# First section's rows sent chunk by chunk to fixed rooms per expert, and the output bias added by TensorE

**Profiler page.** The page is one execution under the profiler, slowest core; times in us unless marked ns, Lnnn a source line. Parts: engine busy times, 40 slices in busy tenths (PEclk is TensorE's granted clock), DMA queues, the critical chain, the costliest instruction groups (busy, mean ns, idle before and its releaser), DMA issues. The chain is left out here.

```text
span 881.3 us, 17449 instructions
## 1 busy us (share of the span) xinstructions
PE 829.1 (94%) x5286; PEld 464.4 (53%) x5287; DVE 637.6 (72%) x1735; ACT 488.2 (55%) x740; POOL 342.7 (39%) x464
## 2 busy tenths in 40 slices
PE   7999899999999999999999999899997899999944
PEld 3565434443444344444444343489664688888833
DVE  7458899999999999999999995257776122226665
ACT  3443467666766676567666766656623344444543
POOL 5443211221122112211221122276477777656773
PEclk9999999999999999999999999999899899999987
DMA  8699356558654664485425500126122666557857
GB/s 263 218 260 235 107 73 80 108 107 145 88 103 79 98 110 85 106 138 74 54 35 59 74 1 26 64 82 215 37 103 104 203 190 183 176 175 224 268 209 244
DMA packets 90443, 114.62 MB, mean 130 GB/s; under 512 B 9232, under 2 KB 70928, under 8 KB 90384
## 3 DMA queue, kind: packets, MB, share of 16 engines
q1 hardware_dynamic: 74176, 85.22, 45.5%
q0 software_dynamic: 7680, 21.11, 6.5%
q10 hardware_dynamic: 8528, 7.50, 2.7%
HBM read 62.74 MB, written 50.66 MB: 129 GB/s over the span
## 5 line engine op out<-in xcount | busy, mean ns | idle before, releaser
L760 ACT ACTIVATE work<-ps 128x1024 f32<-128x1024 f32 (+3 forms) x384 | 293.9, 809 | 154.4 <-PE ps L833 151.8
L715 POOL TENSOR_SCALAR_AFFINE_SELECT work<-work 128x512 f32<-128x512 f32 x128 | 81.6, 637 | 371.6 <-ACT work L760 371.6
L378 DVE TENSOR_REDUCE m_neg<-ps 128x1 f32<-128x512 f32 (+2 forms) x304 | 194.8, 684 | 10.4 <-PE ps L354 5.7
L374 DVE CUSTOM_DVE_ANT_0 ps<-ps,wgu 128x384 f32<-128x384 f32 (+1 forms) x256 | 154.3, 648 | 15.9 <-PE ps L354 15.5
L354 PE MATMUL ps<-stacks 96*128 96x512 bf16 (+3 forms) x528 | 143.8, 328 | 3.5 <-DVE m_neg_late L374 1.5
L833 PE MATMUL ps<-stacks 99*128 99x512 bf16 (+3 forms) x528 | 125.4, 326 | 2.2 <-ACT work L760 1.7
L848 PE MATMUL ps<-work,vg 128*32 128x512 f32 (+3 forms) x1056 | 110.8, 497 | 0.4 <-POOL work L715 0.2
L1130 POOL DMA_INDIRECT z_back<-v_home,home x96 | 93.0, 969 | 43.5 <-issue 22.5
L354 PEld LDWEIGHTS ps<-stacks 96*128 96x128 bf16 x528 | 49.1, 97 | 94.7 <-DVE m_neg L378 30.9
L1560 PE MATMUL ps<-wgu,work 128*128 x384 | 91.7, 382 | 0.0
L1393 DVE TENSOR_TENSOR work<-work,ps 128x256 f32<-128x256 f32 x48 | 20.2, 421 | 93.6 <-ACT work L1201 93.6
(11 more groups left out here) (156 smaller groups left out, 1189.5 us busy)
## 6 DMA issues: line engine op xcount, KB each, us to landing
stacks<-qk_parts SPq DMA_DIRECT2D x132, 128.0 KB, 6.7
work<-y_sorted SPq DMA_DIRECT2D x48, 260.0 KB, 2.9
y_sorted<-wgu SPq DMA_DIRECT2D x7, 1560.0 KB, 8.0
work<-z_back SPq DMA_DIRECT2D x32, 256.0 KB, 4.4
wgu<-qk_parts SPq DMA_DIRECT2D x60, 128.0 KB, 6.4
qk_parts<-work SPq DMA_DIRECT2D x16, 384.0 KB, 5.8
qk_parts<-a_all SPq DMA_DIRECT2D x16, 384.0 KB, 6.3
work<-in_xT SPq DMA_DIRECT2D x8, 512.0 KB, 5.2
```

Of the source, the lines that this page charges most:

```text
L374: dve.tensor_tensor_reduce(out=scores, in0=scores, in1=wide_mask[:, CH - w:], scale=-1.0, scalar=-NEG, op0=ALU.add, op1=ALU.min, accum_out ...
L378: dve.tensor_reduce(dst, ps[:, bank, 0:heads * w].rearrange("p (h k) -> p h k", h=heads), AX.X, ALU.max, negate=True).then_inc(reduced, 1)
L715: pool.affine_select(out=blk_, in_=blk_, compare_op=ALU.is_ge, fill=0.0, base=0, pattern=[[0, GH], [1, P]], channel_multiplier=-1).then_in ...
L760: act.activation(probs[:, s + 2 * pair:s + 2 * pair + 2, off:CH], ps[:, SCORE_BANK + 2 * pair:SCORE_BANK + 2 * pair + 2, off:CH], ACT.Exp, ...
```

**Old kernel.**

- Median of three executions: 880.61 us (880.3 to 880.7)
- Profiled execution, its own time: 883.18 us
- Its span in the trace: 881.3 us
- TensorE busy: 829.1 us (94% of the span)
- VectorE busy: 637.6 us (72%)
- ScalarE busy: 488.2 us (55%)
- GpSimd busy: 342.7 us (39%)
- Mean granted TensorE clock: 0.977

**Computes.**

```python
def _L0_attn_ref(x, Wq, bq, Wk, bk, Wv, bv, Wo, bo):      # x: 4 x 1024 x 256, 16 heads of 16
    q, k, v = (split_heads(x @ W + b) for W, b in ((Wq, bq), (Wk, bk), (Wv, bv)))
    ...                                                   # causal softmax attention
    return out @ Wo + bo
def _L0_ffn_ref(x, gate_w, expert_bias, ...):             # 16 experts of 128, top 2
    scores = jax.nn.sigmoid(x @ gate_w)
    _, selected = jax.lax.top_k(scores + expert_bias[None, :], K)
    ...                                                   # top scores divided by their sum
    shared = jax.nn.silu(x @ shared_gate_w) * (x @ shared_up_w) @ shared_down_w
    for e in range(E):
        g, u = jnp.split(x @ experts_gate_up[e], 2, axis=-1)
        routed = routed + comb[:, e:e + 1] * (jax.nn.silu(g) * u @ experts_down[e])
    return shared + routed
x = _layernorm(x + _L0_attn_ref(x, ...))
x = _layernorm(x + _L0_ffn_ref(x, ...))
```

**Change tried.** The first section no longer waits for the counts of all its chunks. Each expert has a fixed room of 21 blocks in a larger sorted array, and a running count of its rows; so the rows of a chunk have their places as soon as that chunk is counted, and GpSimd sends 12 of the 40 tiles' copies between the layer norms of the last chunks. VectorE counts and places chunk by chunk. The sync engine writes 128 blank rows behind the last row of every expert, with 32 DMAs at an address read at run time. For each block of a pair it reads the block's place at run time, and so loads a pair with two DMAs where one did before. TensorE no longer waits for the second section's blocks ahead of the first section's pairs. The bias is split by GpSimd, on three partitions during attention, into three bfloat16 rows, whose sum TensorE adds with one more matmul of 512 columns for each half chunk.

```diff
+FIRST = SPLIT[0]
+ROOM = SEC_TILES[0] + 1
+LEAST = TOPK * SEC_TILES[0]
...
+        n, shift = (LEAST, E * ROOM - LEAST) if g == 0 else (0, 0)
...
-        y_sorted = [dram(f"y_sorted{g}", (SEC_BLOCKS[g] * P, ROW), F32) for g in range(SECTIONS)]
-        z_back = dram("z_back", (TRASH + TRASHES * P, D), F32)
+        y_sorted = [dram(f"y_sorted{g}", ((E * ROOM + E if g == 0 else SEC_BLOCKS[g]) * P, ROW), F32)
+                    for g in range(SECTIONS)]
+        z_back = dram("z_back", (TRASH + (TRASHES + E) * P, D), F32)
...
-        def add_bias(pool, c):
...
+        def bias_rows(pool):
+
...
+            pool.tensor_copy(hi, bo_all[0:3, :]).then_inc(bias_step, 1)
+            pool.wait_ge(bias_step, 1)
+            pool.tensor_tensor(rest, bo_all[0:3, :], hi, ALU.subtract).then_inc(bias_step, 1)
+            pool.wait_ge(bias_step, 2)
+            pool.tensor_copy(mid, rest).then_inc(bias_step, 1)
+            pool.wait_ge(bias_step, 3)
+            pool.tensor_tensor(lo, rest, mid, ALU.subtract).then_inc(bias_step, 1)
+            pool.wait_ge(bias_step, 4)
+            for r, part in enumerate((hi, mid, lo)):
+                pool.tensor_tensor(part, *only(part, r), ALU.mult).then_inc(bias_step, 1)
+            pool.wait_ge(bias_step, 7)
+            pool.tensor_tensor(hi, hi, mid, ALU.add).then_inc(bias_step, 1)
+            pool.wait_ge(bias_step, 8)
+            for k in range(2):
+                pool.tensor_tensor(bo_rows[0:3, k * D:(k + 1) * D], hi, lo, ALU.add).then_inc(bias_ready, 1)
...
@@ -728,6 +755,11 @@
...
+                    pool.wait_ge(big_loaded, 16 * 8)
+                    for h in range(2):
+                        pool.wait_ge(v_copied[h], CHUNKS)
+                    pool.wait_ge(hi_ready, 4 * CHUNKS)
+                    bias_rows(pool)
...
@@ -740,8 +772,6 @@
...
-                pool.wait_ge(big_loaded, 16 * 8)
-                add_bias(pool, 0)
...
+                sp.wait_ge(tails_ready, 1)
+                sp.wait_ge(tail_ids_written, 1)
+                _, tails = nc.values_load_multi_w_load_instructions(
+                    tail_row[0:1, 0:E], engines=[mybir.EngineType.SP], min_val=0, max_val=E * ROOM * P - P,
+                    skip_runtime_bounds_check_because="an expert's rows are at most its room less one block")
+                for e in range(E):
+                    sp.dma_start(y_sorted[0][bass.ds(tails[e], P), 0:D], bo_all[:, :]).then_inc(tails_stored, 16)
+                    sp.dma_start(y_sorted[0][bass.ds(tails[e], P), D:ROW], tail_ids[:, e, :].bitcast(F32))\
+                        .then_inc(tails_stored, 16)
+                sp.wait_ge(tails_stored, 2 * 16 * E)
+                sp.wait_ge(blocks_ready, 1)
...
                     def load_rows(n, k2, r):
+                        if g == 0:
+                            _, at = nc.values_load_multi_w_load_instructions(
+                                block_place[0:1, bass.ds(2 * n, 2)], engines=[mybir.EngineType.SP], min_val=0,
+                                max_val=E * ROOM + E - 1,
+                                skip_runtime_bounds_check_because="places are within the rows by their making")
                         wait_count(sp, ysT_ready, n - 1)
                         wait_count(sp, home_ready, n - 1)
-                        sp.dma_start(ys[r], y_rows[g][:, bass.ds(2 * n - BLOCK_AT[g], 2), :])\
-                            .then_inc(ys_loaded[r], 16)
+                        for k in range(2):
+                            block = at[k] if g == 0 else 2 * n + k - BLOCK_AT[1]
+                            sp.dma_start(ys[r][:, k:k + 1, :], y_rows[g][:, bass.ds(block, 1), :])\
+                                .then_inc(ys_loaded[r], 16)
...
-                def scatter(g, i):
...
+                def send_tile(g, j, t, q):
...
+                FIRST_SENDS = [(j, c, t) for turn in range(FIRST + 1) for j, c in ((0, turn), (1, turn - 1))
+                               if 0 <= c < FIRST for t in range(c * CT, (c + 1) * CT)]
+
+                def send_first(low, high):
+
+                    for j, c, t in FIRST_SENDS[low:high]:
+                        if t % CT == 0:
+                            if j == 0:
+                                pool.wait_ge(rows_ready, c + 1)
+                            else:
+                                pool.wait_ge(scattered[0][0][c], 16 * CT)
+                                write_ids(1, t, t + CT)
+                                pool.wait_ge(ids_written, c + 2)
+                        send_tile(0, j, t, c)
...
                 write_ids(0, 0, TILES)
-                add_bias(pool, 1)
+                pool.iota(tail_ids[:, :, :], [[P, E], [0, ROW - D]], base=TRASH + TRASHES * P, channel_multiplier=1)\
+                    .then_inc(tail_ids_written, 1)
+                pool.wait_ge(ids_written, 1)
+                sent = 0
                 for c in range(CHUNKS):
                     deviation(c)
-                    if c + 2 < CHUNKS:
-                        add_bias(pool, c + 2)
-                pool.wait_ge(ids_written, 1)
-                SCATTERS = [TOPK * t for t in SEC_TILES]
-                for g in range(SECTIONS):
-                    pool.wait_ge(rows_ready, g + 1)
-                    for i in range(SCATTERS[0] if g == 0 else SENT_BEFORE):
-                        scatter(g, i)
+                    some = 3 if 3 <= c < CHUNKS - 1 else 0
+                    send_first(sent, sent + some)
+                    sent += some
+                send_first(sent, len(FIRST_SENDS))
+                pool.wait_ge(rows_ready, FIRST + 1)
+                for i in range(SENT_BEFORE):
+                    scatter(i)
                 for n in range(PAIRS):
...
                     for i in range(2):
-                        dve.wait_ge(xb_ready, CT * c + 2 * i + 2)
+                        if i == 0:
+                            dve.wait_ge(x_loaded[c % len(xr)], 16 * (c // len(xr)) + 16)
                         dve.wait_ge(wo_ready, 2 * c + i + 1)
...
+                def pick_chunk(c):
+
+                    tiles = slice(c * CT, (c + 1) * CT)
+                    dve.wait_ge(route_step, RS * (c + 1))
+                    link(dve.tensor_tensor(pick_of[:, :, tiles, :],
+                                           iota_e[:, :].unsqueeze(1).unsqueeze(1).broadcast_to((P, TOPK, CT, E)),
+                                           chosen[:, :, tiles].unsqueeze(3).broadcast_to((P, TOPK, CT, E)),
+                                           ALU.is_equal))
+                    dve.tensor_tensor(pick_b[:, 0:CT, :], pick_of[:, 0, tiles, :], pick_of[:, 1, tiles, :], ALU.add)\
+                        .then_inc(picked, 1)
+
+                def chunk_rows(c):
+
+                    tiles = slice(c * CT, (c + 1) * CT)
+                    dve.wait_ge(counted, c + 1)
+                    inside = ps[:, COUNT_BANK, 0:CT * E].rearrange("p (t e) -> p t e", e=E)
+                    link(dve.tensor_tensor(chunk_base, inside, first_free.unsqueeze(1).broadcast_to((P, CT, E)),
+                                           ALU.add))
+                    dve.tensor_tensor(first_free, first_free, ps[:, COUNT_BANK, CT * E:(CT + 1) * E], ALU.add)\
+                        .then_inc(counts_used, 1)
+                    dve.wait_ge(counts_used, c + 1)
+                    link(dve.tensor_tensor(chunk_prod, pick_of[:, :, tiles, :],
+                                           chunk_base.unsqueeze(1).broadcast_to((P, TOPK, CT, E)), ALU.mult))
+                    link(dve.tensor_reduce(row_f[0][:, :, tiles], chunk_prod, AX.X, ALU.add))
+                    dve.tensor_copy(row_of[:, :, tiles], row_f[0][:, :, tiles]).then_inc(rows_ready, 1)
...
@@ -1330,8 +1437,13 @@
 
                 def expert_ends(g):
 
-                    dve.wait_ge(counted, g + 1)
-                    total = ps[:, COUNT_BANK, SEC_TILES[g] * E:(SEC_TILES[g] + 1) * E]
+                    if g == 0:
+                        total = cnt[7]
+                        link(dve.scalar_tensor_tensor(total, iota_e[:, :], -float(ROOM * P), first_free, ALU.mult,
+                                                      ALU.add))
+                    else:
+                        dve.wait_ge(counted, FIRST + 1)
+                        total = ps[:, COUNT_BANK, SEC_TILES[g] * E:(SEC_TILES[g] + 1) * E]
                     link(dve.tensor_scalar(cnt_i[0], total, float(P - 1), None, ALU.add))
                     link(dve.tensor_scalar(cnt_i[1], cnt_i[0], P.bit_length() - 1, None, ALU.arith_shift_right))
...
+                    if g == 0:
+                        link(dve.tensor_scalar(places, cnt[0], -1.0, float(ROOM), ALU.mult, ALU.add))
+                        link(dve.scalar_tensor_tensor(places[:, E - 1:E], cnt[a][:, E - 1:E], -float(LEAST),
+                                                      places[:, E - 1:E], ALU.add, ALU.add))
+                        return cnt[a], None
...
@@ -1366,7 +1483,13 @@
```

(145 more changed lines are left out.)

**Estimate beforehand.** GpSimd's sends bound the experts' start, at most 9.7 us to win; chunks 4 to 5 us longer less 2, and half of 3 us for the table, left 5 us gained: 875.5 us, range 870.5 to 881.

**Effect.** The kernel needs nearly the same time, 0.5% more.

The changed kernel takes 884.78 us (median of ten, 883.12 to 887.67) against 880.63 us before: slower, 1.005 times, with a 95% interval of 1.0035 to 1.0065. The forecast was 875.5 us and faster. The executions of the changed kernel lie further apart than those before. The profiled one took 885.93 us, 2.75 us more than the profiled one before.

A forecast was written before the change was run, and what follows sets the result against it.

The forecast's parts named there:

- TensorE's and VectorE's own path up to the first expert matmul: Ahead of the experts: shared expert ends near 683 us, first expert matmul at about 684 us, 5 us gained.
- The sends were what the experts waited for: First section: GpSimd's sends set the path; with the change they end near 664 us, rows read back by about 671 us.
- The first layer norms no longer wait for GpSimd's additions: Start of the chunks: GpSimd's bias additions, 2.77 us a chunk, leave the first layer norms, worth about 2 us once.
- The rival named in the prediction: Pairs: run-time places and second DMA slow loads, 0.5 us on 28 pairs, 14 us, about 890 us; chance of slower 0.11.
- The bias on TensorE: Eight chunks: two more matmuls each, an estimated 0.5 us a chunk.
- the chunk stage: Chunks ahead of the shared expert: 4 to 5 us longer, less 2 us from the first layer norms.
- the other limit of a chunk: VectorE in the chunks: busy 12.73 of 15 us, gets counts and places, 1.5 us a chunk, room for about half.
- The block table of VectorE: Shared stage: more work on the block table costs VectorE some 3 us, half of it on the path.
- The step from VectorE's last addition of the shared expert to the first expert matmul: End of shared stage: shared expert ends near 683 us, first expert matmul follows at about 684 us.
- the removed wait: Between shared expert's end at 678.96 us and first expert matmul at 688.69 us: about 9.7 us can be won, no more.

**Why the prediction was wrong.**

The forecast was 875.5 us, about 5 us faster; the kernel became 4.15 us slower. The main cause: the change removed the wait for the sent rows, as it was meant to, but TensorE's path ahead of that point grew by more, most of all by the sixteen matmuls that add the bias. TensorE ended the shared expert at 686.34 us instead of 676.90, 9.4 us later, where the rows had let the first expert matmul start at 688.69 before. With the bias matmuls alone left out the changed kernel took 879.36 us, level with the kernel before (ratio 1.0002, 0.998 to 1.0023), so they cost about 4.2 us by the ratios, the largest single part of the miss of 9.3 us. With the bias on TensorE as the only change the kernel before took 888.41 us, 1.0112 times its time (1.0083 to 1.0141). The sends alone, with the bias added by GpSimd, came to 881.95 us, 1.0018 times (0.9995 to 1.0042): without the bias matmuls too the sends brought no gain.

The step that failed is TensorE's and VectorE's own path up to the first expert matmul. The prediction had VectorE's last addition of the shared expert end near 683 us, 4 us later than before, and the matmul at 684. The addition ended at 688.62 us, 9.7 us later, and the matmul started at 690.80.

Right:
- The sends were what the experts waited for, and they left the path: the last of them moved from 680 us to 668 us, where 664 was forecast, and the loads began at 671.3 us, 15 us before TensorE ended the shared expert. (The 28 sends behind the chunks began at 632.3 us, where 628 was forecast.)
- The first layer norms no longer wait for GpSimd's additions, put at about 2 us once: TensorE's idle time in the chunks fell by 1.7 us.
- The rival named in the prediction, a slower load by run-time places and two DMAs, did not come: the pairs took 159.2 us against 158.7 us.

Wrong:
- The bias on TensorE was put at 0.5 us a chunk, an estimate for which no row was named, and the chunk stage at 2 to 3 us net. A half chunk's projection with its bias took 2.24 us instead of 1.73: 0.32 us for the bias matmul and 0.19 us more for the eight that follow it. That is 1.0 us a chunk. With the counts a steady chunk went from 6.94 to 8.15 us, and the stage grew by 5.0 us, though 1.8 us of slow clock in the profiled execution before did not come again. With 1.0 us a chunk in place of 0.5 the prediction's own sum has 4 us less of gain, and 1 us of the 5 is left.
- VectorE was expected to be the other limit of a chunk. It was not, as long as the bias was there: it was busy 6.76 us of 8.15. It is a limit beside TensorE, at 7.35 to 7.7 us, when the matmuls are left out.
- The cost of splitting the bias was left out of the sum, without a reason. It took GpSimd 6.3 us at the seam of two attention steps, where a mask was due, and TensorE waited 2.09 us; attention took 2.6 us longer and ended 1.8 us later. With the splitting moved to a quiet place the wait was gone and attention took 456.4 us, against 456.1 before and 458.7 in the changed kernel. The time of that kernel, 883.26 us, doesn't settle it: its interval overlaps that of the changed kernel.
- The block table of VectorE was put at 1.5 us on the path. The shared stage grew by 2.7 us. All of it is idle time of TensorE, 4.46 us instead of 1.75: 1.98 us is one new wait for the picks, behind VectorE's table, and 1.0 us is a longer wait for ScalarE early in the stage (2.39 us instead of 1.39), less a wait of 0.4 us that is gone. Its busy time stayed at 54.5 us, though 1.5 us of counting had moved to the chunks, because the granted clock fell to 0.50 (1.2 GHz) from about 665 to 669 us, right behind the wait for the picks: the eight matmuls there took 3.13 us instead of 1.97. The wait and the clock together cost 3.7 us. The fall does not come each time: in two other kernels with the same wait of 1.98 us the clock stayed up and the eight took 1.97 us. With the table moved behind the picks the kernel took 891.88 us, since TensorE then waited 8.57 us for the additions; VectorE's longest free stretch in this stage was 4.8 us. Before, then after:

```profile
656.79 0.72 PE L1514 MATMUL ps<-pick_b,ones_b 128*128 128x192 bf16 x12
657.49 1.97 PE L1533 MATMUL ps<-wsd,wqk 128*128 128x256 f32 x8
```

```profile
664.47 0.26 PE L1642 MATMUL ps<-pick_b,before_b 128*128 128x208 bf16 x1 [1.98 <-DVE pick_b L1422]
664.57 1.10 PE L1644 MATMUL ps<-pick_b,ones_b 128*128 128x192 bf16 x12
665.75 3.13 PE L1663 MATMUL ps<-wsd,wqk 128*128 128x256 f32 x8
```

- The step from VectorE's last addition of the shared expert to the first expert matmul was taken as about 1 us. It was 2.2 us (4.46 us from TensorE's last matmul of the shared expert). ScalarE's twelve diagonals (128x128 matrices of weights, used only behind the pairs), 3.7 us, used to run while all waited for rows; with the rows there they became the wait. With the diagonals made beside later pairs the matmul came 2.4 us after TensorE's last, but the next pair then waited 1.17 us for its rows, and the kernel took 883.53 us, which the intervals don't tell from the changed kernel.

The prediction held that the removed wait was worth up to its length less small terms. It had two of these too small (the bias, the step to the first expert matmul), one at nothing (the splitting), and one, the table, without the wait and the slow clock behind it. By TensorE's marks, attention with 1.8 us, the chunks with 5.0, the shared expert with 2.7 and the 4.5 us of gap that were left make 14.0 us against the 11.8 us of wait that stood there before; the pairs add 0.5 us, and the span is 2.6 us longer. The medians differ by more, 4.15 us, because the profiled execution before lies 2.6 us above its median and that of the changed kernel 1.2 us above its own. What stays open is why equal code differs so much from trace to trace: attention took 458.7 us in the changed kernel and 460.1 us in the one without bias matmuls, and from the first expert matmul to the end, with almost the same code, the eight traces have 190.2 to 193.1 us. Effects of 1 or 2 us can therefore be seen in a trace and are not settled by these timings.

**What to carry to other kernels.**

A long wait on the critical path hides what other engines do behind it. Before pricing its removal, list what runs in its shadow and where every other engine ends: the gain is the distance to the second latest of them, not to the one that was looked at. Moving work off an engine that was only late in one stage onto the engine that is full in nearly all of them costs almost all of that work's time (6.8 of 8.2 us here), and a helper's preparation belongs where that helper has a gap, which the timeline shows.

**What the runs showed of the hardware.**

- A matmul of 3 partitions is no cheaper than one of 96. In the changed kernel's timeline the bias matmul of 3 partitions and 512 columns comes 0.32 us ahead of the next one, and the eight behind it take 1.92 us where they took 1.73 us:

```profile
598.41 0.39 PE L1610 MATMUL ps<-wqk,ones_b 3*128 3x512 bf16 x1
598.73 1.99 PE L1613 MATMUL ps<-wo,work 128*128 128x256 f32 x8
600.65 0.38 PE L1610 MATMUL ps<-wqk,ones_b 3*128 3x512 bf16 x1
600.97 1.99 PE L1613 MATMUL ps<-wo,work 128*128 128x256 f32 x8
602.80 0.20 PE L1642 MATMUL ps<-pick_b,before_b 128*128 128x80 bf16 x1
```

The Trainium skill, page "TensorE: Matmul & The Clock Gate", section "Why this matters for your kernels", says that a single matmul with a contraction of 32 takes the same time as one of 128. By that rule the two should take the same time, and the trace agrees: 0.38 us here, and 0.39 us for one of attention's matmuls of 96 partitions and the same columns:

```profile
141.42 0.39 PE L360 MATMUL ps<-wgu 96*128 96x512 bf16 x1
```

The same page's section "Back-to-back issue gap" puts the isolated gap at N / 2.4 + 2.5 ns, an estimate of 0.22 us for 512 columns; the trace has 0.32 us to the next matmul, where kind and weights change, and the measurement decides.

- GpSimd takes as long for 3 partitions as for 128. A subtraction of 3x256 took 0.68 us, an addition of 128x256 before the change 0.69 us (2.77 us for four). From the changed kernel's timeline:

```profile
133.94 0.68 POOL L442 TENSOR_TENSOR bv_all<-bo_all,wv 3x256 f32<-3x256 f32 x1
135.15 0.66 POOL L446 TENSOR_TENSOR wv<-bv_all,wv 3x256 bf16<-3x256 f32 x1
```

The Trainium skill, page "GPSIMD Engine Reference", section "2. Architecture", has each of the eight cores own 16 partitions in ordinary work; by that, three partitions lie with one core, which has as much to do as it has in a full tile, and the trace agrees.
- Two loads of half a pair were as good as one: the pairs kept their pace of 3.25 us with both. The 32 blank stores, half of them of 16 bytes a row, left the sync engine about 0.51 us apart from 635.30 to 652 us, and no wait on the chain of waits is put down to them.
- VectorE's operations can take more than twice as long beside GpSimd's additions. In the kernel with the sends alone, where GpSimd adds the bias, VectorE's comparison for the picks took 0.71 us and the sum of the picks 0.63 us while GpSimd was adding; the same sum took 0.25 us when the additions had ended, and in the changed kernel, without additions, the two took 0.29 and 0.22 us. VectorE's top 2 search took 0.41 us in both. The first four lines are of the kernel with the sends alone:

```profile
598.60 0.25 DVE L1373 TENSOR_TENSOR pick_b<-picks 128x64 bf16<-128x64 f32 x1
604.33 2.83 POOL L433 TENSOR_TENSOR work<-work,bo_all 128x256 f32<-128x256 f32 x4
605.88 0.71 DVE L1369 TENSOR_TENSOR picks<-iota_e,chosen 128x128 f32<-128x128 f32 x1
606.62 0.63 DVE L1373 TENSOR_TENSOR pick_b<-picks 128x64 bf16<-128x64 f32 x1
...
601.12 0.29 DVE L1391 TENSOR_TENSOR picks<-iota_e,chosen 128x128 f32<-128x128 f32 x1
601.45 0.22 DVE L1395 TENSOR_TENSOR pick_b<-picks 128x64 bf16<-128x64 f32 x1
```
